# The sum of the rotated halves on GpSimd, its residual one group later, parts stored by halves

## The edit

VectorE no longer adds the two rotated halves; GpSimd does, into one of two buffers that lie in `prob`. ScalarE's copies and VectorE's residual of the rotary half of a group come one group later, after the plain half of the next. The parts are stored and waited for by halves (plain, rotary). The copies of the values stand between the last rotary copies, and the first scores wait for two of the four value copies, the second pair for all.

```diff
--- before.py
+++ after.py
@@ -336,7 +336,6 @@
         y = x2
         yT = sb("yT", [P, KT, T])
         parts = sb("parts", [P, 2, 2, PARTS, BANK], BF16)
-        rot, rot_b = sb("rot", [P, BANK]), sb("rot_b", [P, BANK])
         v_next = sb("v_next", [P, TILES, H, DH])
         v = sb("v", [P, TILES, H * VW + DH])
         qa, ka = sb("qa", [P, UB, UH, T], BF16), sb("ka", [P, UB, UH, T], BF16)
@@ -344,6 +343,7 @@
         prob = sb("prob", [P, 4, 2, BANK])
         yo_h, yo_l = halves("yo", at)
         res = prob[:, 2:4]
+        rot, rot_b = prob[:, 0], prob[:, 1]
         mx = sb("mx", [P, UH, TILES, ROW_PARTS])
         nmax = sb("nmax", [P, UH, TILES])
         m_parts, m_res = sb("m_parts", [UH * TILES, PARTS, P], BF16), sb("m_res", [UH * TILES, P])
@@ -353,19 +353,25 @@
 
 
         qk = [f"{a}{s}" for s in range(4) for a in ("c", "e", "r")]
+        late_step = ("he", "me", "re", "le")
+
+        def behind(*names):
+
+            return [f"{a}{s - (a in late_step)}" for s in range(4) for a in names if s or a not in late_step]
+
         f_pe = Steps(sem("front_pe"), ["et0", "et1", "h0", "h1", "h2", "h3", "x0", "x1", "x2", "x3"] + qk
                      + [f"v{k}" for k in range(4)])
         f_act = Steps(sem("front_act"), ["et0", "et1", "h0", "h1", "h2", "h3", "ln", "rs", "xh0", "xh1", "xh2", "xh3"]
-                      + [f"{a}{s}" for s in range(4) for a in ("hc", "mc", "he", "me")] + [f"v{k}" for k in range(4)])
+                      + behind("hc", "he", "mc", "me") + ["v0", "he3", "v1", "me3", "v2", "v3"])
         norm_steps = [f"ag{t}" for t in range(TILES)] + ["var", "n1", "n2", "n3", "n4"]
         f_dve = Steps(sem("front_dve"), [f"st{t}" for t in range(TILES)] + norm_steps + ["xl0", "xl1", "xl2", "xl3"]
-                      + [f"{a}{s}" for s in range(4) for a in ("rc", "t1", "t2", "qe", "re")])
+                      + behind("rc", "re", "t1", "t2") + ["re3"])
         f_norm, b_norm = (Steps(sem(f"{n}_normed"), [f"xn{t}" for t in range(TILES)]) for n in ("front", "back"))
-        f_pool = Steps(sem("front_pool"), [f"{a}{s}" for s in range(4) for a in ("lc", "le")])
+        f_pool = Steps(sem("front_pool"), behind("lc", "le", "qe") + ["le3"])
         emb_loaded = Moves(sem("emb_loaded"), TILES, free=0)
         row_of_ready = Steps(sem("row_of_ready"), ["copied"])
         h_stored = Moves(sem("h_stored"))
-        parts_stored = [Moves(sem("q_parts_stored"), 4), Moves(sem("k_parts_stored"), 4)]
+        parts_stored = [[Moves(sem(f"{x}_parts{y_}_stored"), 2) for y_ in range(2)] for x in "qk"]
         v_moved = Steps(sem("v_moved"), ["0", "1"])
 
         aug_loaded = [Moves(sem(f"aug{q}_loaded"), 9) for q in range(UB)]
@@ -446,7 +452,7 @@
                 sp.dma_start(dst, src).then_inc(const_loaded, 16)
             sp.wait_ge(const_made, 2)
 
-            for m in (h_stored, *parts_stored, *aug_loaded, m_stored, m_loaded, zeroed,
+            for m in (h_stored, *parts_stored[0], *parts_stored[1], *aug_loaded, m_stored, m_loaded, zeroed,
                       h_loaded, h2_stored, x2_stored, x2T_stored):
                 sp.sem_inc(m.sem, 16)
 
@@ -460,19 +466,27 @@
                 sp.dma_start(rows("h", b), hx[:]).then_inc(h_stored.sem, 16)
 
             def front2(b):
+                def store(s, y_):
+
+                    c, side = divmod(s, 2)
+                    last = "ce"[y_]
+                    alone(sp, f_pool.sem, f_pool.by(f"l{last}{s}", b), waited_sp)
+                    alone(sp, f_act.sem, f_act.by(f"m{last}{s}", b), waited_sp)
+                    sp.dma_start(
+                        keep["parts"][b, side, :, y_, :, BANK * c:BANK * (c + 1)].rearrange("p r t -> r p t"),
+                        parts[:, side, y_]).then_inc(parts_stored[side][y_].sem, 16)
+
                 for s in range(4):
-                    c, side = divmod(s, 2)
-                    alone(sp, f_pool.sem, f_pool.by(f"le{s}", b), waited_sp)
-                    alone(sp, f_act.sem, f_act.by(f"me{s}", b), waited_sp)
+                    store(s, 0)
+                    if s:
+                        store(s - 1, 1)
+                store(3, 1)
+
+            def load_aug(b, q):
+
+                for side in range(2):
                     for y_ in range(2):
-                        sp.dma_start(
-                            keep["parts"][b, side, :, y_, :, BANK * c:BANK * (c + 1)].rearrange("p r t -> r p t"),
-                            parts[:, side, y_]).then_inc(parts_stored[side].sem, 16)
-
-            def load_aug(b, q):
-
-                for side in range(2):
-                    alone(sp, parts_stored[side].sem, parts_stored[side].by(b), waited_sp)
+                        alone(sp, parts_stored[side][y_].sem, parts_stored[side][y_].by(b), waited_sp)
                 heads = slice(UH * q, UH * (q + 1))
                 features = [keep["parts"][b, side].rearrange("part y (d h) t -> (part y d) h t", h=H) for side in range(2)]
 
@@ -646,7 +660,7 @@
                     pe.wait_ge(v_moved.sem, v_moved.end(b))
 
                     if left >= UB:
-                        pe.wait_ge(f_act.sem, f_act.end(b + 1))
+                        pe.wait_ge(f_act.sem, f_act.by("v1", b + 1))
                     else:
                         pe.wait_ge(b_dve.sem, b_dve.by("a3", b - 1))
                 if at_first(u):
@@ -692,6 +706,8 @@
                 for s in range(NS):
                     blocks = [k for k in range(MAX_FROM[s], MAX_FROM[s + 1]) if left >= 2]
                     for p in range(2):
+                        if p and s == 0 and q == 0 and left >= UB:
+                            pe.wait_ge(f_act.sem, f_act.by("v3", b + 1))
                         scores(s, p)
                         if s == TURN_STEP and p == 0 and left:
                             if left >= 2:
@@ -793,22 +809,46 @@
                     half, ct = divmod(k, KT)
                     act.wait_ge(f_pe.sem, f_pe.by(f"x{k}", b))
                     a(xn_h[:, ct, BANK * half:BANK * (half + 1)], st[:, k, :], ACT.Copy).then_inc(f_act.sem, 1)
-                for s in range(4):
+
+                def high_mid(s, y_):
+
                     c, side = divmod(s, 2)
-
-                    act.wait_ge(parts_stored[side].sem, parts_stored[side].by(b, 2 * (s // 2)))
-                    act.wait_ge(f_pe.sem, f_pe.by(f"c{s}", b))
-                    a(parts[:, side, 0, 0, :], st[:, 3 * s % 4, :], ACT.Copy).then_inc(f_act.sem, 1)
-                    act.wait_ge(f_dve.sem, f_dve.by(f"rc{s}", b))
-                    a(parts[:, side, 0, 1, :], res[:, s % 2, 0, :], ACT.Copy).then_inc(f_act.sem, 1)
-                    act.wait_ge(f_dve.sem, f_dve.by(f"qe{s}", b))
-                    a(parts[:, side, 1, 0, :], rot[:], ACT.Copy).then_inc(f_act.sem, 1)
-                    act.wait_ge(f_dve.sem, f_dve.by(f"re{s}", b))
-                    a(parts[:, side, 1, 1, :], res[:, s % 2, 1, :], ACT.Copy).then_inc(f_act.sem, 1)
-                act.wait_ge(v_moved.sem, v_moved.before(b))
-                for k in range(4):
+                    stored = parts_stored[side][y_]
+                    high, mid = ((f_pe, "c"), (f_dve, "rc")) if y_ == 0 else ((f_pool, "qe"), (f_dve, "re"))
+                    source = st[:, 3 * s % 4, :] if y_ == 0 else rot[:, s % 2]
+
+                    def put_high():
+                        act.wait_ge(stored.sem, stored.by(b, s // 2))
+                        act.wait_ge(high[0].sem, high[0].by(f"{high[1]}{s}", b))
+                        a(parts[:, side, y_, 0, :], source, ACT.Copy).then_inc(f_act.sem, 1)
+
+                    def put_mid():
+                        act.wait_ge(mid[0].sem, mid[0].by(f"{mid[1]}{s}", b))
+                        a(parts[:, side, y_, 1, :], res[:, s % 2, y_, :], ACT.Copy).then_inc(f_act.sem, 1)
+
+                    return put_high, put_mid
+
+                def values(k):
                     act.wait_ge(f_pe.sem, f_pe.by(f"v{k}", b))
                     a(v_next[:, 2 * k:2 * k + 2].rearrange("p t h d -> p (t h d)"), st[:, k, :], ACT.Copy).then_inc(f_act.sem, 1)
+
+                for s in range(4):
+                    high_c, mid_c = high_mid(s, 0)
+                    high_c()
+                    if s:
+                        high_e, mid_e = high_mid(s - 1, 1)
+                        high_e()
+                    mid_c()
+                    if s:
+                        mid_e()
+                act.wait_ge(v_moved.sem, v_moved.before(b))
+                high_e, mid_e = high_mid(3, 1)
+                values(0)
+                high_e()
+                values(1)
+                mid_e()
+                values(2)
+                values(3)
 
             def rsqrt(dve_steps, act_steps, b, *_):
 
@@ -911,15 +951,23 @@
             gather(1, range(TILES))
 
             def front2(b):
+                def low(s, y_):
+                    c, side = divmod(s, 2)
+                    n = "ce"[y_]
+                    stored = parts_stored[side][y_]
```

(61 more changed lines are left out.)

## The program it belongs to

```python
x = layernorm(h)
q_lat = (x @ Wq_down).reshape(b, t, H, L)
q_c = einsum('bthl,ld->bhtd', q_lat, Wq_up_c)      # the same for k
q_e = einsum('bthl,ld->bhtd', q_lat, Wq_up_e)
rot = stack((-q_e[..., 1::2], q_e[..., 0::2]), -1).reshape(q_e.shape)
q = concatenate([q_c, q_e * cos + rot * sin], -1)
v = einsum('bthl,ld->bhtd', v_lat, Wv_up)
att = softmax(where(causal, q @ k.T / 4, -inf))
```

## Where the time went without the edit

| | |
|---|---|
| time, median of 3 runs | 2401.57 us (2395.63 to 2402.03) |
| the profiled execution's own time | 2402.63 us |
| its span | 2400.9 us |
| TensorE busy | 2080.1 us (87%) |
| VectorE busy | 1466.6 us (61%) |
| ScalarE busy | 1060.2 us (44%) |
| GpSimd busy | 806.0 us (34%) |
| the front stage from 1237 to 1269 us: TensorE, VectorE, ScalarE, GpSimd busy | 25.05, 19.49, 13.76, 9.31 us of 32 |
| granted TensorE clock in that stretch | 1.00 |

### Profiler output for the unedited kernel

One profiled execution on the slowest core, in us unless ns is written; L12 is line 12 of the kernel. 1 busy time (PEld: TensorE's weight loads), 2 busy tenths in 40 slices (PEclk: granted clock), 3 DMA queues, 4 the chain that ended last, 5 costly groups with the idle time before them and its releaser, 6 DMA issues. The chain is left out here.

```text
span 2400.9 us, 34683 instructions
## 1 busy us (share of the span) xinstructions
PE 2080.1 (87%) x13253; PEld 1338.8 (56%) x13253; DVE 1466.6 (61%) x2777; ACT 1060.2 (44%) x1556; POOL 806.0 (34%) x1087
## 2 busy tenths in 40 slices
PE   4689998999998998999999999759986999999890
PEld 4435454454454454454454444338875888888780
DVE  3386877777777777777777775263223544544464
ACT  1305646646646646646646546511112333433110
POOL 2313233333333334234233213226770110000677
PEclk9759999999999999999999998969998999999995
DMA  3334424424424424525514521145764243322786
GB/s 108 88 63 104 104 64 113 123 65 112 125 67 107 131 62 111 133 56 119 137 57 111 110 69 49 57 152 168 245 198 160 97 140 118 120 99 86 233 259 200
DMA packets 185378, 283.19 MB, mean 118 GB/s; under 512 B 22940, under 2 KB 152604, under 8 KB 178972
## 3 DMA queue, kind: packets, MB, share of 16 engines
q1 hardware_dynamic: 170876, 245.30, 36.9%
q0 software_dynamic: 14336, 35.67, 5.0%
HBM read 145.79 MB, written 135.00 MB: 117 GB/s over the span
## 5 line engine op out<-in xcount | busy, mean ns | idle before, releaser
L1044 DVE TENSOR_REDUCE mx<-sm 128x1 f32<-128x512 f32 (+3 forms) x1216 | 741.1, 656 | 190.3 <-PE sm L623 179.8
L844 ACT ACTIVATE prob<-st 128x1024 f32<-128x1024 f32 (+3 forms) x768 | 593.8, 810 | 328.3 <-PE st L669 321.7
L623 PE MATMUL sm<-ka,qa 96*128 96x128 bf16 (+3 forms) x2304 | 452.9, 288 | 27.5 <-DMA ka<-qk_parts 16.8
L939 POOL TENSOR_SCALAR_AFFINE_SELECT prob<-prob 128x256 f32<-128x256 f32 x512 | 207.0, 407 | 658.1 <-ACT prob L844 653.4
L669 PE MATMUL st<-qa,ka 99*128 99x512 bf16 (+3 forms) x1536 | 390.8, 338 | 41.3 <-issue 17.4
L623 PEld LDWEIGHTS sm<-ka,qa 96*128 96x128 bf16 x2304 | 192.1, 101 | 333.7 <-DVE mx L1044 205.4
L684 PE MATMUL pv<-prob,v 128*32 128x512 f32 (+3 forms) x3072 | 333.6, 508 | 2.9 <-POOL prob L939 2.4
L669 PEld LDWEIGHTS st<-qa,ka 99*128 99x128 bf16 x1536 | 132.5, 100 | 204.0 <-ACT prob L844 68.7
L921 POOL TENSOR_TENSOR parts<-prob,parts 128x512 bf16<-128x512 f32 x64 | 74.4, 1163 | 311.0 <-ACT parts L803 218.4
L1502 POOL DMA_INDIRECT room<-expert_out,idx x128 | 127.7, 998 | 137.5 <-DMA expert_out<-eo 99.0
L1480 POOL DMA_INDIRECT queues<-row,idx x128 | 128.8, 1006 | 52.4 <-issue 32.5
(11 more groups left out here) (215 smaller groups left out, 3582.0 us busy)
## 6 DMA issues: line engine op xcount, KB each, us to landing
qk_parts<-parts SPq DMA_DIRECT2D x64, 384.0 KB, 3.3
ka<-qk_parts SPq DMA_DIRECT2D x192, 128.0 KB, 7.9
queues<-zero SPq DMA_DIRECT2D x32, 640.0 KB, 3.4
xg<-queues SPq DMA_DIRECT2D x40, 512.0 KB, 4.3
expert_out<-eo SPq DMA_DIRECT2D x40, 512.0 KB, 2.9
qa<-qk_parts SPq DMA_DIRECT2D x32, 384.0 KB, 4.8
h_rows<-hx SPq DMA_DIRECT2D x8, 1024.0 KB, 4.4
qa<-qk_parts SPq DMA_DIRECT2D x32, 256.0 KB, 5.8
```

The source lines that it names most:

```text
L623: ins = pe.matmul(sm[:, max_bank(k), w * x:w * (x + 1)], qa[0:AUG, slot, hh, P * i:P * (i + 1)], ka[0:AUG, slot, hh, k0:k0 + w], start=par ...
L844: a(prob[:, n % 4, :, off:BANK], st[:, 2 * p:2 * p + 2, off:BANK], ACT.Exp).then_inc(a_exp.sem, 1)
L939: nc.gpsimd.affine_select(out=at, in_=at, compare_op=ALU.is_ge, fill=0.0, base=0, pattern=[[0, 2], [1, P]], channel_multiplier=-1).then_in ...
L1044: nc.vector.tensor_reduce(mx[:, heads[0]:heads[-1] + 1, i, part], sm[:, max_bank(k), 0:w * len(heads)].rearrange("p (h k) -> p h k", k=w), ...
```

## Measured

Faster: a run takes 1.6% less time than it did.

The changed kernel takes 2362.86 us, median of four runs (2360.56 to 2367.3), against 2400.41 us of the kernel before, median of four (2395.63 to 2402.03): ratio 0.9841, 95% interval 0.9824 to 0.9857, or 37.5 us less. The forecast was 2370 us, between 2360 and 2384.

A forecast was written before the change was run, and what follows sets the result against it. TensorE bounds the front stage only in part, a serial chain in each group the rest. Gains of 4.4 us in seven stages and about 3.5 in the first make 34 us; less 3 us, 2370 us, between 2360 and 2384.

The forecast's parts named there:

- The bank waits: Front stage: TensorE's products should hardly wait for PSUM banks that VectorE has not yet read; 3.4 us gone.
- 4.4 us in seven stages: Gain forecast for each of seven front stages: 3.4 us of bank waits and about 1 us at the end.
- 3.5 us in the first: Gain forecast for the first front stage, about 3.5 us, as its successor waits for all copies.
- the tail: End of a front stage: first scores may start after the second of four value copies; about 1 us more.
- The allowance of 3 us: Taken off the 34 us because VectorE's residual, beside a busy GpSimd, may take 1.3 us.
- The offload: Front stage: VectorE's sum, 1.32 us, moves to GpSimd as a third operation of about 1.16 us a group.
- the shorter group: Front stage: a group's work on GpSimd falls to 3.5 us, where TensorE takes 4.3 us a group.
- The way to a slower kernel: Front stages: GpSimd and VectorE slow each other, 7 us a group against 6.3, costing 22 us: 2424 us; slower 0.04.

## Review

### Why the prediction was right, and where it was off

**What made the gain.** The main cause is the order: taking the rotary half of a group one group later breaks the chain of sum, rotary copy, residual and middle copy that used to hold the next group back. With that alone (sum on VectorE, value copies last) the kernel took 2356.23 us, 0.9829 of before, against 0.9841 for the whole change. The stores by halves came along with it; ScalarE's waits for a store were only 2.3 us in all before. With all of the change but the order the kernel took 2396.69 us, 0.9996 of before; that one also has GpSimd's sum inside the chain.

**The bank waits.** The prediction said that TensorE's 3.4 us of waits for PSUM banks would go from each front stage. They went: in the stage that begins near 1207 us TensorE's products and values run without a wait, where two waits of 1.91 and 1.52 us stood. But the forecast had read them from one of the longer stages. In the trace of the kernel before, the two waits come to 2.6 us in five of the eight stages and to 3.4 or 3.5 us in two (the eighth shows only one of them, 2.07 us).

**The size of the gain.** The prediction added these 3.4 us and about 1 us at the end of a stage to 4.4 us in seven stages, and forecast 3.5 us in the first. At equal granted clock a batch gained 4.3 us, and the first stage 3.6. In part this is luck: the first exponential came 4.5 us earlier in the mean of the seven stages (27.2 against 31.6 us from the stage's first copy), of which the bank waits account for some 2.8 to 3.0 us, not 3.4, and the tail for some 1.5, not 1. The two errors offset. The forecast lost accuracy in two more terms:

- The allowance of 3 us, for a residual that would take 1.3 us beside a busy GpSimd, was wrong. The residual takes 0.69 us, as before. In the stage near 1207 us it falls into GpSimd's pauses but for 0.1 us, because it waits for a copy that waits for GpSimd's sum. Without the allowance the sum was 34 us of the 37.5 measured.
- The clock was left out. Before, TensorE idled 2.31 us ahead of the first scores (in the stage from 1237 us), and behind five of seven stages the granted clock fell in the first 12 us of the attention (0.72 to 0.87 there). After the change it fell behind two, each 0.86. By the rough comparison at equal clock this gave some 0.5 us a batch.

**The offload was no part of the gain.** The prediction counted the move of the sum to GpSimd among the reasons for the shorter group. The move is a cost: with the sum back on VectorE and the rest of the change left, the kernel took 2342.88 us, 0.976 of before, some 20 us less than with it. GpSimd needs 1.29 us for the sum and runs it behind two subtractions of some 1.16 us, so that the last rotary copy of a stage waits 2.39 us for it, and the values and scores behind it. On VectorE that wait is 0.51 us, although the sum mostly takes 1.56 us there: in the last group of a stage it begins 0.04 us behind the product with the sine, where GpSimd's begins 0.96 us behind it.

**The tail.** The prediction gave the value copies between the last rotary copies about 1 us a stage. Their worth hangs on where the sum runs. With GpSimd's sum, putting them last again took 2392.87 us, 30 us more, or 3.7 us a stage: the idle ahead of the first scores grew to 3.31 us and more, and the clock fell behind all seven stages. With VectorE's sum, the same step cost 13 us (2356.23 against 2342.88), or 1.7 us a stage. So of the 30 us that this part is worth in the change, 17 only pay for GpSimd's sum. The forecast had neither the cost of that sum nor this size of the tail. That they nearly offset, so that the whole change (0.9841) comes out like the order alone (0.9829), is luck too.

**The way to a slower kernel.** It asked for GpSimd's operations at 2.3 us each. They took 1.16 us (the subtractions) and 1.29 us (the sum, forecast at about 1.16). VectorE's two products of a group, each with one operand in PSUM, ran beside GpSimd's subtractions and took 0.68 us; its residual hardly met them.

### What to carry to other kernels

Where each group of a pipeline runs through several engines in turn, it is worth trying first to move the long branch one group later, with a second buffer; here that made the whole gain, before any work changed engine. Moving an operation to an engine with less to do lost 20 us here, as its result came later: look at where it would stand in that engine's line and who waits for it last. An idle of 2 to 3 us ahead of a TensorE stage can cost more than itself if the clock falls after it (here a batch grew by 4.0 us where its first exponential came 2.4 us later), so a cut in such a wait is to be read together with the granted clock behind it.

### What the runs showed of the hardware

VectorE's sum of two SBUF operands takes 0.69 us alone and more beside GpSimd. With the sum on VectorE and the new order, the timelines of GpSimd and of VectorE in one group:

```profile
1198.31 2.29 POOL L961 TENSOR_TENSOR parts<-prob,parts 128x512 bf16<-128x512 f32 x2 [2.68 <-ACT parts L827]
```

```profile
1198.82 0.69 DVE L1080 TENSOR_TENSOR prob<-st,sin 128x512 f32<-128x512 f32 x1
1199.55 1.59 DVE L1082 TENSOR_TENSOR prob<-prob 128x512 f32<-128x512 f32 x1
```

The product with the sine, which has one operand in PSUM, takes 0.69 us in the midst of GpSimd's work; the sum ends at 1201.14, 0.54 us after GpSimd (1200.60). In the group before it a sum that begins 0.89 us into a subtraction of GpSimd takes 0.83 us and ends 0.55 us after it. This fits a sum that waits for GpSimd to end. The Trainium skill, page "SBUF — State Buffer", section "Who interferes with whom", says that a VectorE instruction with two SBUF inputs contends with a GpSimd instruction that reads SBUF, and that the order of issue decides which one is held up. The trace agrees, with 0.69 us alone and 1.59 us beside GpSimd.

The fall of the granted clock goes with the idle just ahead of the scores, but not as a fixed step. Seven stages of each kernel lead into the attention. In the first 12 us of the attention the clock fell behind all seven with 3.31 to 3.63 us of idle (GpSimd's sum, value copies last), behind five with 2.27 to 2.31 us (the kernel before), behind two with 0.40 to 0.69 us and then some 0.97 us (the changed kernel), and behind none with 1.25 to 1.61 us (the order alone), with at most 0.18 us and then 0.97 us (the rotary half back in its own group), or without an idle (the changed kernel with VectorE's sum). With the rotary half back in its own group it did fall, but earlier: in three of the seven stages, right behind a bank wait of 2.16 to 2.23 us, and not behind nine other such waits. In the last of these stages it was 0.50, that is 1.2 GHz, from 1255.2 to 1257.2 us. Why it fell behind two stages of the changed kernel, and behind none with a longer single idle, stays open.
